# Two graph layers: the left scores as a column of the first weight product, spread by transpositions

**Trace summary.** The page is one execution under the profiler, slowest core; times in us unless marked ns, Lnnn a source line. Parts: engine busy times, 40 slices in busy tenths (PEclk is TensorE's granted clock), DMA queues, the critical chain, the costliest instruction groups (busy, mean ns, idle before and its releaser), DMA issues.

```text
span 428.3 us, 7153 instructions
## 1 busy us (share of the span) xinstructions
PE 397.8 (93%) x2832; PEld 370.9 (87%) x2832; DVE 296.8 (69%) x583; ACT 261.7 (61%) x348; POOL 36.5 (9%) x49
## 2 busy tenths in 40 slices
PE   0199999999999999999996989999999999999996
PEld 0189999999999999999885878888888888889985
DVE  1478469998999699799699654545555555555663
ACT  0334478887878687684372665656665666666541
POOL 0231001001000004001037000000000000000000
PEclk9999999999999999999998999999999999999999
DMA  6836003544253333000031023322332222333000
GB/s 185 256 105 192 2 0 100 157 140 142 61 176 112 98 98 98 0 2 2 0 135 64 0 99 110 112 109 101 110 113 89 100 107 112 116 136 118 12 14 24
DMA packets 18362, 39.68 MB, mean 93 GB/s; under 512 B 2592, under 2 KB 7968, under 8 KB 16288
## 3 DMA queue, kind: packets, MB, share of 16 engines
q1 hardware_dynamic: 8800, 22.55, 14.9%
q0 software_dynamic: 8448, 16.78, 13.3%
q10 hardware_dynamic: 1088, 0.00, 0.1%
HBM read 37.23 MB, written 2.10 MB: 92 GB/s over the span
## 4 chain that ended last, share of the span: by engine, by line
PE 86%; DVE 6%; issue 5%; ACT 2%; POOL 0%; DVEq 0%; POOLq 0%; ACTq 0%
PE ps L226 19%; PE ps L969 14%; PE ps L867 7%; PE ps L868 7%; PE ps L973 7%; PE ps L882 7%; PE ps L884 7%; PE ps L883 7%; PE ps L956 7%; PE ps L940 3%; PE ps L825 2%; DVE em L520 1%; DVE stage_lo L527 1%; DVE z_sb L520 1%; DVE hh_lo L711 1%
## 5 line engine op out<-in xcount | busy, mean ns | idle before, releaser
L969 PE MATMUL ps<-s_hl,pt_hi 128*128 128x512 f32 x256 | 93.1, 402 | 0.0
L460 ACT CAST pt_hi<-ps 128x512 fp32r<-128x512 f32 x64 | 34.7, 589 | 65.4 <-PE ps L956 65.3
L882 PE MATMUL ps<-ab_hi,e_hi 128*128 128x258 f32 x256 | 72.4, 283 | 0.0
L883 PE MATMUL ps<-ab_lo,e_hi 128*128 128x256 f32 x256 | 72.1, 282 | 0.0
L884 PE MATMUL ps<-ab_hi,e_lo 128*128 128x258 f32 x256 | 72.1, 281 | 0.0
L973 PE MATMUL ps<-s_hl,pt_lo 128*128 128x256 f32 x256 | 69.3, 281 | 0.0
L867 PE MATMUL ps<-ab_hi,adj_ring 128*128 128x258 f32 x256 | 61.7, 282 | 0.0
L868 PE MATMUL ps<-ab_lo,adj_ring 128*128 128x258 f32 x256 | 61.7, 282 | 0.0
L969 PEld LDWEIGHTS ps<-s_hl,pt_hi 128*128 128x128 f32 x256 | 48.2, 188 | 10.3
L735 DVE CUSTOM_DVE_ANT_0 em<-ps,mask 128x1024 f32<-128x1024 f32 x32 | 39.0, 1219 | 20.8 <-issue 19.1
L973 PEld LDWEIGHTS ps<-s_hl,pt_lo 128*128 128x128 f32 x256 | 48.1, 188 | 0.7
(11 more groups left out here) (116 smaller groups left out, 728.9 us busy)
## 6 DMA issues: line engine op xcount, KB each, us to landing
adj_ring<-in_adj_t_dram POOLq DMA_DIRECT2D x16, 1024.0 KB, 5.5
mask<-in_adj_dram SPq DMA_DIRECT2D x16, 1024.0 KB, 4.8
x_sb<-in_x_dram SPq DMA_DIRECT2D x4, 512.0 KB, 9.5
out_dram<-o_sb SPq DMA_DIRECT2D x16, 128.0 KB, 1.7
w_raw<-in_L_gnn_W_sa_dram SPq DMA_DIRECT2D x1, 256.0 KB, 4.6
a_bc<-in_L_gnn_a_sa_dram SPq DMA_DIRECT2D x1, 256.0 KB, 6.6
w_raw<-in_L_gnn_W_gcnb_dram SPq DMA_DIRECT2D x1, 256.0 KB, 7.9
w_raw<-in_L_gnn_edge_w_dram SPq DMA_DIRECT2D x1, 256.0 KB, 5.1
```

The costliest lines, as they stand in the source:

```text
L882: nc.tensor.matmul(ps[:, t, 0:DX], hi, ab_hi[:, j, 0, 0:DX], start=(j == 0), stop=False)
L883: nc.tensor.matmul(ps[:, t, 0:D], hi, ab_lo[:, j, 0, 0:D], start=False, stop=False)
L969: return nc.tensor.matmul(ps[:, 6 + i % 2, :], pt_hi[:, j, :], s_hl[:, j, :, :], start=(j == 0), stop=(j == NT - 1))
```

**Timings so far.**

- time, median of 3 (range): 428.45 us (427.99 to 428.91)
- profiled execution: time, span: 429.95 us, 428.3 us
- granted TensorE clock: 0.996 of full
- busy: TensorE, VectorE, ScalarE, GpSimd: 397.8, 296.8, 261.7, 36.5 us

**Task.**

```python
h  = relu(layernorm(x))
hw = h @ W_sa                                  # N x 256
s_left, s_right = hw @ a_sa[0, :256], hw @ a_sa[0, 256:]
scores = s_left[:, None] + s_right[None, :]
e = where(adj != 0, exp(-leaky_relu(scores, 0.01)), 0)
x_a = (e / (e.sum(1, keepdims=True) + 1e-5)) @ hw
x_b = adj @ (h @ W_gcnb) + b_gcnb
x = x + sigmoid(attn_a * x_a + attn_b * x_b)   # attn_a, attn_b: gates from adj @ h, h
```

**Modification.** The left weight vector goes to the last column of the first weight matrix, so the left score of every row comes out of the weight products as column 259 of `ab_hi` and `ab_lo`; the separate product, its operands and its four copies between the tiles go. VectorE adds the two parts to `s_left` (128 x 16). After the first quarter of the adjacency products of block 0, TensorE makes 16 transpositions, each of one column of `s_left` repeated 128 times, which puts the left scores over all partitions into banks 0 to 3; ScalarE copies them to `sl_bc`, and the sums start behind that.

```diff
--- before.py
+++ after.py
@@ -83,6 +83,7 @@
             e_lo = sb("e_lo", [P, ER, 2, GN], f32r, l0)
             sl_bc = sb("sl_bc", [P, N], f32, l0)
             s_right = sb("s_right", [P, NT], f32, l0)
+            s_left = sb("s_left", [P, NT], f32, l0)
             gate_x = sb("gate_x", [P, NT, 2], f32, l0)
             gate_z = sb("gate_z", [P, GT, 2], f32, l0)
             gate_t = sb("gate_t", [P, GT, 2], f32, l0)
@@ -102,9 +103,6 @@
                 a_bc = sb("a_bc", [P, 2 * D], f32, w0)
                 w0_hi = sb("w0_hi", [P, KD, 2, DE], f32r, w0)
                 w0_lo = sb("w0_lo", [P, KD, 2, DE], f32r, w0)
-                u_left = sb("u_left", [P, KD], f32, w0)
-                ul_hi = sb("ul_hi", [P, KD, P], f32r, w0)
-                ul_lo = sb("ul_lo", [P, KD, P], f32r, w0)
                 u_junk = z_sb[:, 2, :, :]
             ew = sb("ew", [P, EW, 2, GN], f32, l0)
 
@@ -155,6 +153,7 @@
         sthi_ready, stlo_ready = sem("sthi_ready"), sem("stlo_ready")
         g_done, g_hi, g_lo = sem("g_done"), sem("g_hi"), sem("g_lo")
         sl_done, sl_ready = sem("sl_done"), sem("sl_ready")
+        sleft_ready = sem("sleft_ready")
         sr_ready, gx_ready, ab_ready = sem("sr_ready"), sem("gx_ready"), sem("ab_ready")
         adj_loaded = [sem(f"adj_loaded{g}") for g in range(4)]
         adj_pe = sem("adj_pe")
@@ -272,7 +271,6 @@
             nc.gpsimd.memset(ident[:, :], 0.0).then_inc(ident_z, 1)
             nc.gpsimd.memset(minus_half[:, :], -0.5)
             nc.gpsimd.memset(w0_raw[:, :, 0, D:DX], 0.0)
-            nc.gpsimd.memset(w0_raw[:, :, 0, DX + 1:DE], 0.0)
             nc.gpsimd.memset(w1_raw[:, :, 2 * D + 1:2 * D + 2], 0.0)
             pool.wait_ge(ident_z, 1)
             nc.gpsimd.affine_select(out=ident[:, :], in_=ident[:, :], compare_op=ALU.not_equal, fill=1.0, base=0,
@@ -343,12 +341,9 @@
             act.wait_ge(cols_loaded, 4 * 16)
             act.wait_ge(w0_loaded, 3 * 16)
             act.wait_ge(u_ready, 2 * KD)
-            nc.scalar.copy(ul_hi[:, :, :], u_left[:, :].unsqueeze(2).broadcast_to([P, KD, P]))
             nc.scalar.copy(w0_hi[:, :, :, :], w0_raw[:, :, :, :]).then_inc(wsplit_hi, 1)
             relu_stage(0)
             for g in range(NG):
-                act.wait_ge(sl_done, g + 1)
-                nc.scalar.copy(sl_bc[:, g * GN:(g + 1) * GN], ps[:, 6 + g % 2, :]).then_inc(sl_ready, 1)
                 for t in range(GT):
                     if t == 2 and g + 1 < NG:
                         relu_stage(g + 1)
@@ -414,6 +409,9 @@
                 nc.scalar.copy(x_sb[:, bass.ds(b * GT, GT), :], y).then_inc(x1_kept, 1)
 
             act.wait_ge(sr_ready, 1)
+            act.wait_ge(sl_done, 1)
+            for g in range(NG):
+                nc.scalar.copy(sl_bc[:, g * GN:(g + 1) * GN], ps[:, g, :]).then_inc(sl_ready, 1)
             act.wait_ge(sl_ready, NG)
             score_sum(0, 0)
             score_sum(0, 1)
@@ -532,16 +530,14 @@
 
                 dve.wait_ge(w0_loaded, 3 * 16)
                 for k in range(KD):
-                    for side, dst in enumerate((u_left[:, k:k + 1], w0_raw[:, k, 0, DX:DX + 1])):
+                    for side, dst in enumerate((w0_raw[:, k, 0, DX + 1:DE], w0_raw[:, k, 0, DX:DX + 1])):
                         nc.vector.tensor_tensor_reduce(out=u_junk[:, 2 * k + side, :], in0=w0_raw[:, k, 0, 0:D],
                                                        in1=a_bc[:, side * D:(side + 1) * D], scale=1.0, scalar=0.0,
                                                        op0=ALU.mult, op1=ALU.add, accum_out=dst).then_inc(u_ready, 1)
 
             def split_weights_lo():
                 dve.wait_ge(u_ready, 2 * KD)
-                ul_b = u_left[:, :].unsqueeze(2).broadcast_to([P, KD, P])
                 dve.wait_ge(wsplit_hi, 1)
-                nc.vector.tensor_tensor(ul_lo[:, :, :], ul_b, ul_hi[:, :, :].bitcast(f32), ALU.subtract)
                 nc.vector.tensor_tensor(w0_lo[:, :, :, :], w0_raw[:, :, :, :], w0_hi[:, :, :, :].bitcast(f32),
                                         ALU.subtract).then_inc(wsplit, 1)
 
@@ -569,6 +565,8 @@
 
 
             dve.wait_ge(g_lo, NT)
+            nc.vector.tensor_tensor(s_left[:, :], ab_hi[:, :, 0, DX + 1].bitcast(f32),
+                                    ab_lo[:, :, 0, DX + 1].bitcast(f32), ALU.add).then_inc(sleft_ready, 1)
             nc.vector.tensor_tensor(s_right[:, :], ab_hi[:, :, 0, DX].bitcast(f32), ab_lo[:, :, 0, DX].bitcast(f32),
                                     ALU.add).then_inc(sr_ready, 1)
             nc.vector.tensor_tensor(gate_x[:, :, :], ab_hi[:, :, 1, DX:DE].bitcast(f32),
@@ -835,11 +833,6 @@
                 pe.wait_ge(stlo_ready, g + 1)
                 if g == 0:
                     pe.wait_ge(wsplit, 1)
-                every = slice(0, GN)
-                if g >= 2:
-                    pe.wait_ge(sl_ready, g - 1)
-                three_products(ps[:, 6 + g % 2, :], lambda k: ul_hi[:, k, :], lambda k: ul_lo[:, k, :],
-                               stage(stage_hi, g, every), stage(stage_lo, g, every)).then_inc(sl_done, 1)
                 for t in range(GT):
                     if t == 2 and g + 1 < NG:
                         transpose_group(g + 1)
@@ -853,7 +846,14 @@
                                               lambda k: w0_lo[:, k, c, :])
                     last.then_inc(g_done, 1)
 
-            pe.wait_ge(sl_ready, NG)
+            def spread_left():
+
+                pe.wait_ge(sleft_ready, 1)
+                for j in range(NT):
+                    last = nc.tensor.transpose(ps[:, j // GT, (j % GT) * P:(j % GT + 1) * P],
+                                               s_left[:, j:j + 1].broadcast_to([P, P]), ident[:, :])
+                last.then_inc(sl_done, 1)
+
             def gcn_quarter(b, q):
 
                 if q == 0:
@@ -888,9 +888,12 @@
 
 
             pe.wait_ge(g_lo, NT - 2)
-            for q in range(4):
+            gcn_quarter(0, 0)
+            spread_left()
+            for q in range(1, 4):
                 gcn_quarter(0, q)
             pe.wait_ge(ab_ready, 2)
+            pe.wait_ge(sl_ready, NG)
             with pe.Fori(0, NG - 1) as b:
                 for p in range(PAIRS):
                     attention_pair(b, p)
```

**Estimate beforehand.** TensorE was taken to bound the kernel where the change acts, busy without a gap. Minus 2.8 us for the earlier start plus 3.9 for transpositions and waiting gave 1.1 us slower: 429.5 us, range 427.6 to 430.5.

**Effect.** Run time went up by 0.74%.

The changed kernel takes 431.18 us (median of 5, 430.92 to 432.44), the kernel before 428.31 us (median of 5, 427.49 to 428.91). The ratio is 1.0074, 95% interval 1.0054 to 1.0093: slower by 2.3 to 4.0 us. The profiled execution took 430.96 us.

A forecast was written before the change was run, and what follows sets the result against it.

The forecast's parts named there:

- earlier start of the adjacency products: End of the weight products, block 0: adjacency products start at about 52.8 instead of 55.58 us, a gain of 2.8 us.
- 16 transpositions: TensorE, after a quarter of block 0's adjacency products: they cost 1.6 us, as eight take about 0.8.
- waits for pairs 0, 1 and 2: Attention of block 0: pairs follow every 3.64 us, TensorE needs 2.88 for one; about 2.3 us of waiting lost.
- wait for the adjacency banks: Before block 1's adjacency products: not named in the prediction, no time put for it.
- The removal gains 2.8 us at the end of the weight products, not its 5.6: Weight products, four groups: the removed product holds TensorE 5.6 us, but waits on VectorE leave a gain of 2.8 us.
- VectorE's 7.1 us of work in a group: Groups after the first: four low parts, staging, normalisation, statistics take about 7.1 us; TensorE's group shrinks from 8.05 to 6.65.
- The first group gains next to nothing: First group of weight products: third tile waits for the first's low part, after statistics and normalisation; gain about 0.2 us.
- The rival, that all 5.6 us come back: Weight products: VectorE does not hold the groups back, full 5.6 us gained, time 426.7 us; chance of faster 0.13.
- The sums start 7.9 us behind the adjacency products, and pair 0 is ready 17.6 behind: Block 0: quarter of adjacency products (3.8 us), transpositions (1.6), copies (about 2.3) come first; TensorE could use pair 0 at 16.9.
- TensorE loses 2.3 us to the first three pairs, and later blocks pass the shift on: Attention of block 0: TensorE waits about 2.3 us for the first three pairs; later blocks have slack, pass the shift on.

The follow-up runs named there:

- the removal alone: The changed kernel without the 16 transpositions and four copies, left scores a constant written by GpSimd at the start: 427.14 us, ratio 0.9966 to the kernel before.

**Why the direction was right and the size too small.**

The main cause of the measured loss (431.18 against 428.31 us, 2.9 us): the score chain of ScalarE and VectorE starts 7.9 us behind the adjacency products of block 0 in place of 1.8, and TensorE, which had that chain's results ahead of time, now waits for it four times between 67 and 81 us of the span: for the weights of pairs 0, 1 and 2, and for the adjacency banks. The last of these waits, 1.9 us, was not in the prediction. The same changed kernel in which the sums do not wait for the transpositions (the left scores a constant), all of TensorE's work kept, reaches the adjacency products of block 1 4.2 us earlier (60.85 against 65.03 us from the first transposition). In the terms of that milestone:

| term | predicted, us | measured, us | by what |
|---|---|---|---|
| earlier start of the adjacency products | -2.8 | -2.5 (first profile of before), -2.9 (second) | 35.26 against 37.72 and 38.14 |
| 16 transpositions | +1.6 | +1.7 | with and without them, nobody waiting: 60.85 and 59.14 |
| waits for pairs 0, 1 and 2 | +2.3 | +2.3 | what is left of 4.2 when the next term is taken off; the gaps in the trace are 0.57, 0.61 and 0.69 us, and the first matmul behind each lasts 0.39 us in place of 0.28 |
| wait for the adjacency banks | not in the sum | +1.9 | banks emptied one pair earlier: 63.11 against 65.03 |
| sum | +1.1 | +3.5 (+3.0) | 65.03 against 61.54 (62.02) |

**"The removal gains 2.8 us at the end of the weight products, not its 5.6": right in size, the reason only in part.** The adjacency products start 2.5 us earlier than in the first trace of the kernel before. With a third pair of banks for the weight products they start another 3.4 us earlier (0.4 us of it since the half pace at the start, told below, ended sooner there: 4.59 against 4.98 us for the first two tiles). So it is the waits for banks that VectorE has still to empty that held most of the gain back. The prediction took VectorE's 7.1 us of work in a group as what sets the pace. The trace has another reason. The second group of the changed kernel took 7.47 us of TensorE (8.05 before), the third 7.45 (8.06), the last 6.05 (7.42): the last got its whole 1.4 us back, the two before it 0.6 each. The third has no statistics left to make, and VectorE was idle for 2.3 us of it, yet it took as long as the second. What held it is the order of VectorE's steps and what these wait for. Here the low part that frees the bank pair stands behind the low part of the stage, and that waits for ScalarE:

```profile
41.09 0.70 DVE L559 TENSOR_TENSOR ab_lo<-ps,ab_hi 128x520 fp32r<-128x520 f32 x1 [1.13 <-ACT ab_hi L353]
42.40 1.23 DVE L525 SCALAR_TENSOR_TENSOR stage_lo<-ps,stage_hi 128x1024 fp32r<-128x1024 f32 x1 [0.61 <-ACT stage_hi L330]
43.54 0.69 DVE L559 TENSOR_TENSOR ab_lo<-ps,ab_hi 128x520 fp32r<-128x520 f32 x1
...
44.38 0.48 PE L225 MATMUL ps<-w_hi,stage_hi 128*128 128x260 f32 x2 [0.21 <-DVE ab_lo L559]
```

No run moved that step, so its share is argued from these lines.

**"The first group gains next to nothing": right.** It ended 14.29 us after the first transposition, against 14.19 in the first trace of the kernel before; 0.2 us of gain were put. The third tile started 11.09 us after the first transposition (26.26 less 15.17 us), behind a low part that VectorE wrote only after its statistics:

```profile
26.26 0.51 PE L225 MATMUL ps<-w_hi,stage_hi 128*128 128x260 f32 x2 [0.69 <-DVE ab_lo L559]
```

In the kernel before the same tile started at 29.09, 11.23 us after the first transposition. The half pace at the start, told below, has a part in it: before, it fell on the separate product, which took 2.70 us in this group (22.24 to 24.94) and not 1.40, and now it falls on the first two tiles, 4.98 us in place of 3.36. The rival, that all 5.6 us come back (426.7 us), falls with the 2.5 us measured.

**"The sums start 7.9 us behind the adjacency products, and pair 0 is ready 17.6 behind": right.** 43.17 less 35.26 is 7.91, and pair 0 started at 52.89 less 35.26, 17.63. A quarter of the adjacency products took 3.81 us (50.43 to 54.24), the transpositions 1.67 (54.24 to 55.91, the next adjacency product), the copies 2.06 us where 2.3 were put. Of the 7.9 us, 2.06 come from the place given to the transpositions: the left scores were ready at 52.18 us (51.99 and 0.19), and the transpositions started at 54.24, behind the quarter. No run put them earlier, where TensorE would have had to wait for the scores, up to 1.75 us.

**"TensorE loses 2.3 us to the first three pairs, and later blocks pass the shift on": the step that failed is what stands between these two.** The 2.3 us came as said. But the sum let TensorE go from pair 2 straight into the adjacency products of block 1. These use the four banks of block 0's adjacency products, and VectorE empties them only behind the low part of pair 3, in program order. That step hangs on the score chain, not on TensorE, so it moved with the chain. Before, it ended 0.3 us ahead of its use (79.10 against 79.40 us in the span), a margin that no list of waits shows. After, it ended at 80.07 and TensorE, done with pair 2 at 78.26, waited 1.9 us. With the emptying moved one pair earlier that kernel took 429.54 us in place of 431.18, with the waits for the pairs left. The same move in the kernel before changed nothing (427.57 against 428.19 us, ratio 0.999 with an interval that holds 1). The prediction put this wait at nothing without naming it; with its 1.9 us the forecast would have been 3.0 us and the time about 431.4 us.

**What the clock did.** While TensorE transposes and makes the first weight products, its pace is half of the later one: a 260-column matmul follows the last in 0.217 us in the changed kernel's first two tiles, and in 0.12 from 24 us on. The profile's row of granted clock gives 1.00 for that stretch, and the pace says otherwise. In the Trainium skill, page "TensorE: Matmul & The Clock Gate", section "What's actually happening", the idle array runs at 1.2 GHz and an active one at 2.4. The slow pace agrees with that (260 columns at 1.2 GHz are 0.217 us); the fast one, 0.12 us, lies a little above the 0.108 of 2.4 GHz. The half pace cost both kernels the same but for tenths. In the changed kernel's profile the waits of block 0, the 1.8 us for the banks too, did not lower the clock: it is 1.00 there, and the mean is 0.996 as before. In one of its five executions the mean was 0.992, and it took 432.44 us. In the kernel with three pairs of banks the granted clock was 0.50 from 78 to 80 us, after a wait of the same length. What decides between the two is not shown.

What stays open: why the end lies another 0.1 to 0.5 us behind what the milestone of block 1 gives, why the kernel with three pairs of banks is 3.4 us ahead at that milestone and only 2.1 us in time, and why the removal alone had a mean clock of 0.99 in its profiled execution, from a longer stretch of half clock between the layers (0.83 against 0.91 over 220 to 240 us).

**What to carry to other kernels.**

When a change delays a producer chain on other engines, list everything that the chain releases, the emptied banks too and not only the data, in program order, and compare each with its first use before the change: the margin of 0.3 us here appears in no list of waits, since nothing waited yet. Taking work from an engine that is busy all the time can still make the kernel slower, when what replaces the work delivers its result later: here TensorE had 1 us less to do, and the score sums, which need the left scores, started 3.7 us later (43.17 against 39.50 us from the first transposition). And compare traces from a common early event and not from the start of the span: here a start that varied by 2.7 us from execution to execution hid most of the loss between the first two profiles (428.3 against 429.3 us of span, 410.4 against 414.1 from the first transposition).

**What the runs showed of the hardware.**

- The first selection of GpSimd starts 10.4 to 10.7 us after the last of its first memsets, with nothing that it waits for in the profile, in seven of eight profiles, and 13.3 us in one. A fill of 1.80 us put ahead of it moved the first transposition from about 15.1 to 16.7 and 17.0 us: in these two profiles the early fill was not free, though the engine shows as idle behind it.
- 16 transpositions of one column repeated 128 times, stationary operand with a step of zero, took 1.67 us from the first to the next matmul, 0.10 each, like those of full tiles (8 in 0.79 us).
- Granted clock after a wait: with three pairs of banks TensorE stood still for 1.78 us, and the granted clock of the windows of 2 us from 76 us on was 0.94, 0.50 and 0.71, then 1.00 again. The changed kernel stood still for 1.77 us at the same place, and its granted clock stayed at 1.00 in the profile.
